# A context loop in which the next pair's first scores stand behind the attend, with its last pair written out

**Trace summary.** The page is one execution under the profiler, slowest core; times in us unless marked ns, Lnnn a source line. Parts: engine busy times, 40 slices in busy tenths (PEclk is TensorE's granted clock), DMA queues, the critical chain, the costliest instruction groups (busy, mean ns, idle before and its releaser), DMA issues.

```text
span 818.8 us, 18453 instructions
## 1 busy us (share of the span) xinstructions
PE 802.6 (98%) x7414; PEld 639.7 (78%) x7414; DVE 420.9 (51%) x922; ACT 319.2 (39%) x678; POOL 361.4 (44%) x268
## 2 busy tenths in 40 slices
PE   6999999999999999999999999999999999999998
PEld 5877777777777777777788778878886888888886
DVE  6633344443444433445846487467687684445151
ACT  4133333333333333343336335264263433426140
POOL 2514444444444443435555354534455574335320
PEclk9999999999999999999999999999999999999999
DMA  8103111111111111113311010201102232243301
GB/s 310 62 12 97 40 46 48 48 48 48 48 48 48 48 48 48 48 61 102 103 53 47 15 44 2 91 25 41 52 2 78 78 102 78 78 154 103 104 1 51
DMA packets 22205, 52.42 MB, mean 64 GB/s; under 512 B 3088, under 2 KB 9360, under 8 KB 22032
## 3 DMA queue, kind: packets, MB, share of 16 engines
q1 hardware_dynamic: 22160, 51.79, 19.3%
HBM read 49.61 MB, written 2.16 MB: 63 GB/s over the span
## 4 chain that ended last, share of the span: by engine, by line
PE 93%; POOL 2%; DVE 2%; DMA 1%; SPq 1%; issue 1%; ACT 0%; POOLq 0%; ACTq 0%
PE proj L133 23%; PE proj L135 21%; PE proj L134 21%; PE quad L133 5%; PE quad L135 5%; PE quad L134 5%; PE quad L1506 2%; PE quad L1453 2%; PE quad L1570 2%; PE quad L1580 2%; PE tr L1489 2%; PE quad L1489 2%; PE tr L1534 1%; DMA mask_raw<-in_mask 1%; POOL unit_hi L477 0%
## 5 line engine op out<-in xcount | busy, mean ns | idle before, releaser
L505 POOL TENSOR_TENSOR unit_lo<-raw,unit_hi 128x1024 fp32r<-128x1024 f32 x50 | 124.1, 2492 | 112.8 <-ACT unit_hi L730 112.1
L133 PE MATMUL proj<-unit_hi 128*128 128x512 f32 x378 | 154.7, 409 | 8.3 <-DVE unit_lo L1266 6.3
L135 PE MATMUL proj<-unit_hi,unit_lo 128*128 128x512 f32 x378 | 148.4, 393 | 0.0
L134 PE MATMUL proj<-unit_lo,unit_hi 128*128 128x512 f32 x378 | 148.0, 392 | 0.0
L133 PE MATMUL proj<-xt_s_hi,unit_hi 128*128 128x512 f32 x256 | 101.2, 395 | 0.0
L134 PE MATMUL proj<-xt_s_lo,unit_hi 128*128 128x512 f32 x256 | 99.8, 390 | 0.0
L135 PE MATMUL proj<-xt_s_hi,unit_lo 128*128 128x512 f32 x256 | 99.6, 389 | 0.0
L133 PEld LDWEIGHTS proj<-unit_hi 128*128 128x128 f32 x378 | 71.3, 189 | 34.3 <-issue 20.7
L135 PEld LDWEIGHTS proj<-unit_hi,unit_lo 128*128 128x128 f32 x378 | 71.2, 188 | 15.8
L134 PEld LDWEIGHTS proj<-unit_lo,unit_hi 128*128 128x128 f32 x378 | 71.4, 189 | 13.1
L692 ACT ACTIVATE probs<-probs,exp_bias 128x257 f32<-128x257 f32 x128 | 63.5, 500 | 30.5 <-DVE exp_bias L1001 30.5
(11 more groups left out here) (203 smaller groups left out, 1478.9 us busy)
## 6 DMA issues: line engine op xcount, KB each, us to landing
raw<-in_units SPq DMA_DIRECT2D x50, 512.0 KB, 3.7
res<-in_ctx_main SPq DMA_DIRECT2D x15, 768.0 KB, 4.4
x_raw<-in_x SPq DMA_DIRECT2D x8, 256.0 KB, 7.7
v_last_now<-vlast_scratch SPq DMA_DIRECT2D x64, 32.0 KB, 1.7
res<-in_x SPq DMA_DIRECT2D x2, 1024.0 KB, 6.1
out<-res SPq DMA_DIRECT2D x8, 256.0 KB, 3.2
mask_raw<-in_mask SPq DMA_DIRECT2D x16, 64.2 KB, 4.0
raw<-in_wq SPq DMA_DIRECT2D x1, 1024.0 KB, 8.6
```

The lines of the kernel that those rows point to most:

```text
L133: pe.matmul(out, left[0], right[0], start=first, stop=False)
L134: pe.matmul(out, left[0], right[1], start=False, stop=False)
L135: return pe.matmul(out, left[1], right[0], start=False, stop=last)
L505: pool.tensor_tensor(lo[:, at, :], unit_raw[v], hi[:, at, :].bitcast(F32), ALU.subtract).then_inc(unit_ready, 1)
```

**Timings so far.**

| | before |
|---|---|
| median of 3 runs | 820.05 us (819.82 to 821.56) |
| the profiled execution | 820.65 us, span 818.8 us |
| TensorE matmul busy | 802.6 us (98%) |
| VectorE busy | 420.9 us (51%) |
| GpSimd busy | 361.4 us (44%) |
| ScalarE busy | 319.2 us (39%) |
| DMA, 16 engines | 19.3% in the largest queue |
| mean granted TensorE clock | 0.998 |
| TensorE in the chain of work that ended last | 93% |
| all idle time of TensorE's matmuls before a named release | 13.0 us: 6.3, 2.0, 1.8, 1.1, 1.0, 0.5 and 0.3 us, each once |

**Reference program.**

```python
def _L0_xattn_ref(x, context, context_mask, Wq, Wk, Wv, Wo):
    q = (x @ Wq).reshape(B, N, HEADS, hd).transpose(0, 2, 1, 3)
    k = (context @ Wk).reshape(B, M, HEADS, hd).transpose(0, 2, 1, 3)
    v = (context @ Wv).reshape(B, M, HEADS, hd).transpose(0, 2, 1, 3)
    scores = jnp.einsum('bhid,bhjd->bhij', q, k) * scale
    scores = jnp.where(context_mask[:, None, None, :], scores, max_neg)
    attn = jax.nn.softmax(scores, axis=-1)
    out = jnp.einsum('bhij,bhjd->bhid', attn, v)
    return out.transpose(0, 2, 1, 3).reshape(B, N, DIM) @ Wo

x = x + _L0_xattn_ref(_layernorm(x), ctx_768, mask_BxS2_bf1, ...)
x = x + _L0_attn_ref(_layernorm(x), ...)
x = x + _L0_ffn_ref(x, ...)
```

**Patch.** On TensorE the first block of scores of the next pair is issued straight behind the attend of this pair, ahead of values 3, inside the loop; the waits that it needs stand ahead of the attend. The very first block of scores comes ahead of the last block of queries. The pair behind the loop is written out, without the merged block. VectorE takes the mask and maximum of that early block ahead of finishing the heads, and the part of the head's finish that needs only the probabilities (`last_values`) comes ahead of both. ScalarE takes both blocks' exponentials in a row. The DMA queue loads four constants (gate, n1, n2, bo) behind the loop and not ahead of it, and no longer waits for the queries ahead of the loop.

```diff
--- before.py
+++ after.py
@@ -412,14 +412,9 @@
 
             sp.wait_ge(last_v_done, 1)
             sp.dma_start(vlast_dram, v_last).then_inc(vlast_out, 16)
-            for bank in range(2):
-                sp.wait_ge(q_done[bank], 4)
             sp.wait_ge(vlast_out, 16)
             for par in range(2):
                 load_last_values(0, par)
-            sp.dma_start(gate_raw[:], gate).then_inc(const_in, 16)
-            for row, vector in zip((n1_all, n2_all, bo_all), (n1, n2, bo)):
-                sp.dma_start(row[:], vector.unsqueeze(0).to_broadcast([P, D])).then_inc(const_in, 16)
             with sp.Fori(0, TILES - 1) as t:
                 for par in range(2):
                     sp.wait_ge(ctx_ready, 2 * t + par + 1)
@@ -431,6 +426,9 @@
                     sp.wait_ge(heads_ready, 2 * t + par + 1)
                     stand_alone(sp, passed_sp)
                     load_last_values(t + 1, par)
+            sp.dma_start(gate_raw[:], gate).then_inc(const_in, 16)
+            for row, vector in zip((n1_all, n2_all, bo_all), (n1, n2, bo)):
+                sp.dma_start(row[:], vector.unsqueeze(0).to_broadcast([P, D])).then_inc(const_in, 16)
             sp.wait_ge(ctx_ready, 2 * TILES - 1)
             load_res(0)
             for v in range(2):
@@ -648,9 +646,8 @@
             add_y(0, 1)
             add_y(0, 2)
             diagonal(13)
-            low_unit(10, (0,))
             diagonal(14)
-            low_unit(10, (1,))
+            low_unit(10)
             diagonal(15)
             low_unit(11, (0,))
             power(2, 1, 0)
@@ -841,17 +838,14 @@
 
             def one_pair(t, par, nxt):
                 exps(t, par, 0)
-                if nxt is not None:
-                    last_key(*nxt)
-                    copy_k(*nxt, 1)
                 exps(t, par, 1)
-                if nxt is not None:
-                    copy_k(*nxt, 3)
+                last_key(*nxt)
+                copy_k(*nxt, 1)
+                copy_k(*nxt, 3)
                 copy_pt(t, par, 0)
                 copy_pt(t, par, 1)
-                if nxt is not None:
-                    copy_v(*nxt, 0)
-                    copy_v(*nxt, 1)
+                copy_v(*nxt, 0)
+                copy_v(*nxt, 1)
                 high_heads(t, par)
 
             with act.Fori(0, TILES - 1) as t:
@@ -860,10 +854,10 @@
             def pair_fourteen():
                 t, nxt = TILES - 1, (TILES - 1, 1)
                 exps(t, 0, 0)
+                exps(t, 0, 1)
                 last_key(*nxt)
                 copy_k(*nxt, 1)
                 high_unit(0, (0,))
-                exps(t, 0, 1)
                 copy_k(*nxt, 3)
                 high_unit(0, (1,))
                 copy_pt(t, 0, 0)
@@ -1028,7 +1022,7 @@
                 dve.wait_ge(q_full[0], 2 * h + j // 2 + 1)
                 dve.tensor_copy(q_t[:, j, h * HALF:(h + 1) * HALF], query_bank[h][0][:]).then_inc(q_done[0], 1)
 
-            def finish_heads(t, par):
+            def last_values(t, par):
 
                 q = 2 * t + par
                 dve.wait_ge(exp_done, 2 * q + 2)
@@ -1039,7 +1033,12 @@
                     last_part[:], probs[:, :, :, MAIN].rearrange("p b g -> p (b g)").unsqueeze(2).to_broadcast([P, 8, HD]),
                     v_last_now[par][:].rearrange("p b (g d) -> p (b g) d", g=4), ALU.mult))
                 chain.wait()
+
+            def finish_heads(t, par):
+
+                q = 2 * t + par
                 dve.wait_ge(pv_full, q + 1)
+                stand_alone(dve, passed_dve)
                 dve.tensor_tensor(heads[:].rearrange("p n d -> p (n d)"), out_bank[par][:, 0:256],
                                   last_part[:].rearrange("p n d -> p (n d)"), ALU.add).then_inc(pv_read[par], 1)
                 dve.wait_ge(pv_read[par], t + 1 + CREDIT)
@@ -1303,20 +1302,18 @@
             dve.wait_ge(vlast_out, 16)
 
             def one_pair(t, par, nxt):
-                mask_max(t, par, 0)
-                if nxt is not None:
-                    copy_k(*nxt, 0)
                 mask_max(t, par, 1)
-                if nxt is not None:
-                    copy_k(*nxt, 2)
+                copy_k(*nxt, 0)
+                copy_k(*nxt, 2)
                 copy_pt(t, par, 0)
-                if nxt is not None:
-                    copy_v(*nxt, 0)
+                copy_v(*nxt, 0)
                 copy_pt(t, par, 1)
-                if nxt is not None:
-                    copy_v(*nxt, 1)
+                copy_v(*nxt, 1)
+                last_values(t, par)
+                mask_max(*nxt, 0)
                 finish_heads(t, par)
 
+            mask_max(0, 0, 0)
             chain.enter(0, 6)
             with dve.Fori(0, TILES - 1) as t:
                 chain.base = chain.before + 6 * t
@@ -1325,7 +1322,6 @@
             chain.leave(TILES - 1)
             one_pair(TILES - 1, 0, (TILES - 1, 1))
             last = TILES - 1
-            mask_max(last, 1, 0)
             mask_max(last, 1, 1)
             add_rows(0, 0, 0)
             add_rows(0, 0, 1)
@@ -1334,6 +1330,7 @@
             add_rows(0, 0, 2)
             normed(0, 0, 0)
             normed(0, 0, 1)
+            last_values(last, 1)
             finish_heads(last, 1)
             add_rows(0, 0, 3)
             add_rows(0, 1, 0)
@@ -1436,7 +1433,7 @@
                                    [w[:, c, :] for w in wv_s], c == 0, c == CC - 1)
                 last.then_inc(v_full[bank], 1)
 
-            def scores(t, par, b):
+            def scores_may_begin(t, par, b):
 
                 q = 2 * t + par
                 if b == 0:
@@ -1446,6 +1443,8 @@
                     pe.wait_ge(k_last_ready, q + 1)
                     pe.wait_ge(q_now_ready, q + 1)
                 pe.wait_ge(s_read, 8 * q + 4 * b + KC)
+
+            def scores(t, par, b):
                 stand_alone(pe, passed_pe)
                 for j in range(4):
                     for a in range(4):
@@ -1489,13 +1488,15 @@
                         last = pe.transpose(probs_bank[b][c][:, g * P:(g + 1) * P], probs[:, b, g, c * P:(c + 1) * P], ident[:])
                     last.then_inc(pt_full[c], 1)
 
-            def attend(t, par):
+            def attend(t, par, nxt=None):
 
                 q = 2 * t + par
                 for bank in range(2):
                     pe.wait_ge(v_done[bank], 2 * q + 2)
                     pe.wait_ge(pt_done[bank], 2 * q + 2 + CREDIT)
                 pe.wait_ge(pv_read[par], t + CREDIT)
+                if nxt is not None:
+                    scores_may_begin(*nxt, 0)
                 stand_alone(pe, passed_pe)
                 for b in range(2):
                     for g in range(KC):
@@ -1718,33 +1719,48 @@
             transpose_x(7)
             values(0, 0, 3)
             pe.wait_ge(last_v_done, 1)
-            for j in range(4):
+            for j in range(3):
                 queries(1, j)
+            scores_may_begin(0, 0, 0)
+            scores(0, 0, 0)
+            queries(1, 3)
 
             def one_pair(t, par, nxt):
-                scores(t, par, 0)
-                keys(*nxt, 0)
+                scores_may_begin(t, par, 1)
                 scores(t, par, 1)
-                for j in range(1, 4):
+                for j in range(4):
                     keys(*nxt, j)
                 values(*nxt, 0)
                 transpose_probs(t, par, 0)
                 transpose_probs(t, par, 1)
                 values(*nxt, 1)
                 values(*nxt, 2)
-                attend(t, par)
+                attend(t, par, nxt)
+                scores(*nxt, 0)
                 values(*nxt, 3)
 
             with pe.Fori(0, TILES - 1) as t:
                 one_pair(t, 0, (t, 1))
                 one_pair(t, 1, (t + 1, 0))
-            one_pair(TILES - 1, 0, (TILES - 1, 1))
             last = TILES - 1
+            scores_may_begin(last, 0, 1)
+            scores(last, 0, 1)
+            for j in range(4):
+                keys(last, 1, j)
+            values(last, 1, 0)
+            transpose_probs(last, 0, 0)
+            transpose_probs(last, 0, 1)
+            values(last, 1, 1)
+            values(last, 1, 2)
+            attend(last, 0)
+            values(last, 1, 3)
+            scores_may_begin(last, 1, 0)
             scores(last, 1, 0)
-            for bank in range(2):
-                pe.wait_ge(v_done[bank], 4 * TILES)
+            pe.wait_ge(v_done[0], 4 * TILES)
             project(0, 0, 0)
+            scores_may_begin(last, 1, 1)
             scores(last, 1, 1)
+            pe.wait_ge(v_done[1], 4 * TILES)
             project(0, 0, 1)
             project(0, 0, 2)
             transpose_probs(last, 1, 0)
```

**Forecast.** The prediction took TensorE, its matmuls busy 98% of the span, to bound the kernel. 14 merged pairs at 0.30 us each save 4.2 us, all else nothing: 815.9 us, between 813.4 and 818.4.

**Effect.** The kernel now needs 0.53% less time.

| | before | after |
|---|---|---|
| median | 819.82 us (819.76 to 821.56, 5 runs) | 815.65 us (815.00 to 817.44, 5 runs) |
| ratio after / before | | 0.9947, 95% interval 0.9934 to 0.9961 |
| the profiled execution, its span | 820.65 us, 818.8 us | 815.00 us, 813.2 us |
| TensorE matmul busy | 802.6 us (98%) | 797.1 us (98%) |

The change gains 4.2 us in the medians. The two profiled executions lie 5.65 us apart. About 1 us of that has nothing to do with the change: ahead of the pairs, where both kernels run the same instructions, TensorE's products start 0.43 us apart up to 11.5 us before and up to 9.4 us after, and 0.23 us apart from then on. The first tile's transposes come at 23.16 and 22.18 us; in a third kernel with the same prologue they came at 23.54 us.

What follows compares the result with a forecast made beforehand.

Steps and rivals of the forecast that it cites:

- TensorE bounds the loop, and what it no longer spends comes off the end: Whole kernel: TensorE matmuls busy 98% of the span, so its saved time is the gain if other engines keep up.
- A merge saves 0.30 us, of bounds 0.18 to 0.49: Each of 14 merged pairs: scores behind the attend add 0.34 us and a hop of 0 to 0.31, not 0.83 us.
- No idle time of TensorE between the pairs: Context loop: the waits view shows no idle time of TensorE's matmuls between the pairs.
- The constants move from one idle stretch of the queue to another: nothing: DMA queue: moving the constants between two idle stretches was to change the time by nothing.
- Behind the loop the number of switches stays: nothing: TensorE behind the loop, as ahead of it: the number of switches between large products and small matmuls stays, worth nothing.
- VectorE late by the product for the last key: Rival, each of 14 pairs: 1.05 us product delays scores 1 some 0.5 us; 7 us lost, 822.9 us; slower 0.07.

**Why the number was right and the reasons only in part.**

The prediction said that the merged scores alone earn 4.2 us, 815.9 us in all; the kernel took 815.65 us. The number was right by luck, by terms that cancel. The main cause of the measured gain is not the merge but the two edits at its side. Alone in the old kernel, the new DMA queue gained 2.4 us (817.72 against 820.13 us, ratio 0.9972, 0.9962 to 0.9981), and GpSimd's new order around one diagonal gained 1.9 us (818.25 us, 0.9981, 0.9973 to 0.9990). The merge together with the written-out last pair, with neither of these, gained nothing (820.34 us, 1.0002, 0.9993 to 1.0010). The three ratios multiplied make 0.9955, and the whole change measured 0.9947 (0.9934 to 0.9961): the parts add up within the interval. The merge itself does save 3.2 us and the last pair pays 1.9 us of it back. Where the other 1.3 us went is shown in part only: in the profiled execution of the merge without the two edits the granted clock fell behind the waits near 80 and 387 us (to 0.50, and to 0.59 on average), and its mean was under 1.00 in ten of twelve executions, against 13 of 28 before.

**TensorE bounds the loop, and what it no longer spends comes off the end.** Right for the pairs as such: in the trace after, 13 merged pairs in a row are shorter by 0.226 us each, with no wait of TensorE between them.

**A merge saves 0.30 us, of bounds 0.18 to 0.49.** The mechanism was right, one switch less for a pair, and the term too large: 0.226 us, 3.2 us for 14. The prediction put the hop from the attend to the scores in the middle between nothing and 0.31 us. In the trace the scores start 1.22 us behind the attend's start, exactly where a product starts without them: the hop costs all that it costs into a product. Going from one small shape to another was no cheaper than going to a large one; what the merge saves is one way in and out. By the prediction's own rows the full hop gives its lower bound, 0.18 us; it became 0.226 because the products behind a hop are late by 0.13 us in all, not by the 0.10 of the second one alone. The Trainium skill, TensorEngine Tiling (Array Packing), Key Properties, says that a change of tiling mode drains TensorE. The trace agrees in that the attend works on 128x32 and the scores on 32x32 tiles, and that hop took as long as the one to a full product, 1.22 us from the attend's start.

**No idle time of TensorE between the pairs.** This step failed. The waits view did name a wait of 2.0 us for GpSimd's low half of the context, which the prediction took to lie elsewhere: it stood at 80.51 us, at the first block of keys in the loop's first round, so the text under the table ahead of the prediction, too, is wrong where it says that only the 1.1 us lay at the pairs. The instruction waited for was the context split, which waited for a mask, which stood in a DMA queue that had waited for the last queries until 57 us. VectorE's product for the last key, which the prediction put at 1.05 us, was read in the very stretch in which that late split ran; in the next fourteen pairs of the same kernel it takes 0.37 or 0.38 us.

**The constants move from one idle stretch of the queue to another: nothing.** This failed for the same reason. The queue was idle for 26 us, but what stood behind the wait was late. Taking out only the wait for the queries gained 1.6 us (818.58 against 820.15 us, 0.9982, 0.9971 to 0.9993), moving only the constants 1.7 us (818.46 us, 0.9981, 0.9970 to 0.9992), and in both traces the wait of 2.0 us was gone: the mask was late by little more than 2 us, and each half made up for that.

**Behind the loop the number of switches stays: nothing.** The number does stay, but time moved there twice. GpSimd's order in the feed-forward layer's attention was in the diff and was not priced: GpSimd had made half of a weight block's low part ahead of the block-diagonal copy of probabilities that TensorE's attend needs there, and had kept TensorE for 1.85 us; with the copy first, 0.4 us are left. And the written-out pair pays back: on VectorE the mask and maximum of the last pair's first scores came ahead of the heads of the pair before, though on TensorE those scores were no longer merged and came one block of values later. The heads were late, then GpSimd's clearing of the buffers for those copies, which ran while VectorE wanted to scale a row maximum (2.81 us instead of 0.17), and TensorE waited 1.79 us. Finishing those heads first, with all the rest of the change, took 812.92 us against 820.13 before (0.9916, 0.9903 to 0.9930); the wait was gone. The Trainium skill, SBUF — State Buffer, Terms, calls the ports that VectorE and GpSimd share a lock that is held for a whole instruction, so that the loser blocks. The trace agrees: the scaling ended 0.02 us behind the clearing.

**VectorE late by the product for the last key.** The prediction's way to a slower kernel, scores 1 waiting in each pair because VectorE is late, is real but rare. With the merge and the old DMA queue it happened once: that product took 2.04 us beside the late context split, and scores 1 waited 0.65 us. With the new queue the split ran elsewhere, and it did not happen in the trace.

What stays open is how much of the gains in the medians is the wait and how much the clock behind it. In some executions TensorE's granted clock fell to half behind a wait of about 2 us, in others not: before, it stayed at 1.00 behind the wait of 2.01 us and fell to 0.64 on average behind that of 1.85. Where it fell behind the wait near 80 us, with the same loop code, TensorE lost 1.46 us more than the wait had grown. Behind the wait in the feed-forward layer's attention the fall cost nothing on the path, as a product a little further on had to wait for VectorE anyway: it started 5.00 us behind the delayed matmuls with the lower clock and 5.01 us without. Taking only executions whose mean granted clock was 1.00, the medians are 819.41 us before (15 of 28), 817.72 with the new queue alone (9 of 11), 818.20 with GpSimd's order alone (9 of 12) and 819.11 with the merge alone (2 of 12): gains of 1.7, 1.2 and 0.3 us, in the same order as above. The trace after shows 1.00 behind its new waits. No run tried to hold the clock, so why it fell in one execution and not in the other is not shown.

**What to carry to other kernels.**

Find where each of the bottleneck engine's few waits stands before pricing a change to its order: here three waits of some 2 us, one of them in the loop and one that the change itself brought, were worth more than 14 merges. One slow row is no price for an instruction that runs in every round: the product put at 1.05 us took 0.37 or 0.38 in the next fourteen pairs. A wait in a DMA queue delays all that stands behind it, so a queue's idle time is no sign that it is early enough. When a loop's last round is written out, every engine's order has to follow the new order of the engine that feeds it: one step left in the loop's order cost 1.9 us or more, more than half of the 3.2 us that the loop had gained.

**What the runs showed of the hardware that was not expected.**

- From matmuls on 128x32 tiles to matmuls on 32x32 tiles TensorE takes as long as to a full product: 1.22 us from the attend's start either way.
- GpSimd's clearing of two buffers, which reads nothing, held up a VectorE instruction on four columns for 2.6 us; it ended 0.02 us behind the clearing. Reductions of VectorE over scores in PSUM, in the same stretch, took their usual 0.42 us.
- A wait of TensorE of 1.6 to 2.3 us sometimes cost nearly twice its length, as the granted clock was half for some us behind it (0.50 in the stretch 82 to 84 us), and sometimes only its length. In the feed-forward layer's attention the clock fell as well (0.64 over 618 to 622 us) and cost nothing, as another wait stood behind it.
